# Weighing the values by groups of query blocks in a windowed-attention layer

### What is the reference?

```python
x = x + 0.5 * spectral(norm(x))            # sqrt((x@cos(theta+tn))^2 + (x@sin(phi+pn))^2)
n = norm(x)
# block on n:
l = layernorm(n, g1, b1)
q, k, v = rope(l @ wq), rope(l @ wk), l @ wv
mask = (j <= i) & (i - j <= 128)
probs = softmax(where(mask, q k^T * HEAD_DIM ** -0.5, min))
h = n + (probs v) @ wo
l2 = layernorm(h, g2, b2)
x = x + h + (silu(l2 @ w1) * (l2 @ w3)) @ w2
x = x + 0.5 * spectral(norm(x))
```

### What does the change do?

`weigh` takes a group of blocks in place of a tile, by the new table `WEIGHED`: the groups are those of the scores, but block 12 is weighed with the last group. `COMPLETE` says how many groups must be weighed before a tile is whole. The products, their shapes and their number stay. Two `keep_warm` calls of one product each leave TensorE's list. The lists of all four engines are ordered anew; of these the diff below shows TensorE's attention part, and short parts of the others.

```diff
-LAST_GROUP = tuple(max(g for g, blocks in enumerate(GROUPS) if blocks[0] < TJ * (t + 1)) for t in range(TILES))
+WEIGHED = ((0, 1, 2, 3), (4, 5, 6), (7, 8, 9), (10, 11), (12, 13, 14, 15))
+COMPLETE = (1, 3, 4, 5)
...
-                act.wait_ge(weighed, QUADS * (t + 1))      # den_ln; normalise on DVE alike
+                act.wait_ge(weighed, QUADS * COMPLETE[t])
...
-            def weigh(t, i):
+            def weigh(g, i):
-                pe.wait_ge(turned, QUADS * LAST_GROUP[t] + i + 1)
-                if t == 0 and i == 0:
+                pe.wait_ge(turned, QUADS * g + i + 1)
+                if g == 0 and i == 0:
                     pe.wait_ge(vbd_ready, 4)
                     pe.wait_ge(ones_made, 1)
-                if t == 1 and i == 0:
+                if g == 1 and i == 0:
                     pe.wait_ge(rot_out[1], 3)
-                if t == 2 and i == 0:
+                if g == 2 and i == 0:
                     pe.wait_ge(vbd_ready, 8)
-                blocks = range(TJ * t, TJ * (t + 1))
                 for r in range(TJ + 1):
-                    for j in blocks:
+                    for j in WEIGHED[g]:
...
-                            ins = mm(CHAIN_BANK[t][part, ...
+                            ins = mm(CHAIN_BANK[j // TJ][part, ...
```

ScalarE at the start and VectorE around groups 2 to 4:

```diff
             turned_x(0)
+            turned_x(1)
             sines()
...
             square()
             x_ln(0)
-            turned_x(1)
             x_exp(0)
...
             turn2(1, 2)
-            normalise(0)
             maximum(2, 0)
             maximum(2, 1)
             maximum(2, 2)
             maximum(2, 3)
-            residual(0)
+            normalise(0)
             turn2(2, 0)
             turn2(2, 2)
-            h_stats_(0)
             maximum(3, 0)
             maximum(3, 1)
             maximum(3, 2)
+            residual(0)
             maximum(3, 3)
+            h_stats_(0)
+            turn2(3, 0)
             normalise(1)
-            turn2(3, 0)
             turn2(3, 2)
             maximum(4, 0)
-            residual(1)
             maximum(4, 1)
             maximum(4, 2)
+            residual(1)
+            normalise(2)
+            h_stats_(1)
             maximum(4, 3)
-            h_stats_(1)
-            normalise(2)
             turn2(4, 0)
```

More of the change, by code:

```diff
@@ L319, in power_2 @@
                 g.tensor_tensor(mag[:, 1, t], sq[:, 1, t, 0:P], sq[:, 1, t, P:2 * P], ALU.add).then_inc(z_pool_2, 1)
+            ones_columns()
             power(1)
@@ L325, in _ @@
             rope_one(0)
-            ones_columns()
             rope_one(1)
             residual_input(0)
+            residual_sum(0)
+            residual_input(1)
             norm2(0)
-            residual_input(1)
+            residual_sum(1)
             residual_input(2)
+            residual_input(3)
             norm2(1)
-            residual_input(3)
-            residual_sum(0)
-            residual_sum(1)
             gate(0)
@@ L503, in _ @@
             square(1)
+            x_exp(1)
             yn_ln(0)
-            x_exp(1)
             yn_exp(0)
             mag_ln(1)
+            square(2)
             mag_exp(1)
-            square(2)
             normedT(0)
             x_ln(2)
+            y_ln(0)
+            mag_ln(2)
             yn_ln(1)
+            x_exp(2)
             yn_exp(1)
-            mag_ln(2)
             mag_exp(2)
-            x_exp(2)
-            normedT(1)
             split_heads(0, 0)
@@ L520, in _ @@
             split_heads(0, 2)
+            y_ln(1)
+            normedT(1)
             yn_ln(2)
             yn_exp(2)
-            y_ln(0)
-            spread_values(0, 0)
+            y_exp(0)
             exp(0, 0)
             exp(0, 1)
+            exp(0, 2)
             normedT(2)
             split_heads(1, 0)
-            exp(0, 2)
             split_heads(1, 1)
@@ L533, in _ @@
             exp(0, 3)
+            spread_values(0, 0)
             spread_values(0, 1)
-            y_exp(0)
             spread_values(0, 2)
@@ L539, in _ @@
             split_heads(2, 1)
+            split_heads(2, 2)
             exp(1, 0)
-            split_heads(2, 2)
             exp(1, 1)
             exp(1, 2)
+            split_heads(2, 3)
             exp(1, 3)
-            split_heads(2, 3)
+            y_ln(2)
+            spread_values(1, 0)
+            spread_values(1, 1)
+            spread_values(1, 2)
             den_ln(0)
-            spread_values(1, 0)
+            exp(2, 0)
             den_exp(0)
[L549 to L552, removed]
             exp(2, 1)
             exp(2, 2)
-            y_ln(2)
             exp(2, 3)
-            spread_values(1, 1)
-            spread_values(1, 2)
-            h_ln(0)
             spread_values(1, 3)
-            den_ln(1)
-            den_exp(1)
-            h_exp(0)
+            y_exp(1)
+            attn_T(0)
             exp(3, 0)
             exp(3, 1)
+            exp(3, 2)
+            den_ln(1)
+            exp(3, 3)
+            den_exp(1)
+            h_ln(0)
             y_exp(2)
-            exp(3, 2)
-            exp(3, 3)
+            h_exp(0)
             attn_T(1)
             normed2T(0)
-            exp(4, 0)
             den_ln(2)
             den_exp(2)
+            exp(4, 0)
             exp(4, 1)
             h_ln(1)
+            exp(4, 2)
             h_exp(1)
-            exp(4, 2)
             attn_T(2)
@@ L597, in _ @@
             sigmoid_out(2)
+            turned_x2(0)
             sigmoid_exp(3)
-            turned_x2(0)
             sigmoid_ln(3)
+            turned_x2(1)
             sigmoid_out(3)
             square_2(0)
-            turned_x2(1)
             x2_exp(0)
-            turned_x2(2)
[L606 to L611, removed]
+            x2_ln(1)
+            x2_exp(1)
+            mag2_ln(0)
+            square_2(1)
+            mag2_exp(0)
+            x2_ln(2)
+            turned_x2(2)
+            mag2_ln(1)
             turned_x2(3)
-            x2_ln(3)
+            mag2_exp(1)
             x2_exp(2)
             square_2(2)
-            mag2_ln(1)
+            x2_ln(3)
             square_2(3)
             mag2_ln(2)
-            mag2_exp(1)
+            x2_exp(3)
             mag2_exp(2)
             mag2_ln(3)
-            x2_exp(3)
             mag2_exp(3)
@@ L734, in normalise @@
             def normalise(t):
-                dve.wait_ge(weighed, QUADS * (t + 1))
+                dve.wait_ge(weighed, QUADS * COMPLETE[t])
                 oT = CHAIN_BANK[t][:, 0:HEADS * (HD + 1)].rearrange("p (h e) -> p h e", h=HEADS)
@@ L796, in _ @@
             x1_stats_(0)
+            norm1(0)
             x_stats_(2)
-            norm1(0)
             x1_(1)
             x1_stats_(1)
+            rotate(0, 0)
+            rope_first(0)
             norm1(1)
-            rotate(0, 0)
             rotate(0, 1)
-            rope_first(0)
+            last_heads(3)
             rope_first(1)
             x1_(2)
-            last_heads(3)
             x1_stats_(2)
-            rotate_both()
             maximum(0, 0)
@@ L812, in _ @@
             maximum(0, 2)
+            rotate_both()
             maximum(0, 3)
@@ L862, in _ @@
             norm2(3)
+            sum_x2(0)
             clamp_up(2)
-            sum_x2(0)
             x2_stats_(0)
@@ L867, in _ @@
             clamp_up(3)
+            sum_x2(1)
             gate(2)
             weight_up(3)
-            sum_x2(1)
+            x2_stats_(1)
+            gate(3)
             sum_x2(2)
-            gate(3)
-            x2_stats_(1)
             x2_stats_(2)
             sum_x2(3)
+            x3_(0)
             x2_stats_(3)
-            x3_(0)
             power_2(2)
+            x3_(1)
             power_2(3)
-            x3_(1)
             x3_(2)
@@ L1025, in weigh @@
                             at = FIRST_ENDS[j] - BQ * (j + 1 - key) if j < TJ else j * WIN + r * BQ
-                            ins = mm(CHAIN_BANK[t][part, VC * i:VC * (i + 1)], prob_T[:, i, at:at + BQ], v_heads[:, key, i, :],
+                            ins = mm(CHAIN_BANK[j // TJ][part, VC * i:VC * (i + 1)], prob_T[:, i, at:at + BQ], v_heads[:, key, i, :],
                                      start=(key == max(j - TJ, 0)), stop=(r == TJ), skip_group_check=True)
@@ L1076, in _ @@
             keep_warm(2, S3)
-            centred_x()
             turned_x(1)
             keep_warm(1, S3)
+            centred_x()
             spectral_first()
@@ L1087, in _ @@
             spectral(2)
+            normedT(0)
+            project(0, 0)
             mask(0, 0)
             mask(0, 1)
-            normedT(0)
+            project(0, 1)
             mask(0, 2)
-            project(0, 0)
-            project(0, 1)
             normedT(1)
             mask(0, 3)
+            mask(1, 0)
+            score(0)
             project(1, 0)
             project(1, 1)
-            score(0)
+            shift(0, 0)
             values(0)
-            values(1)
-            shift(0, 0)
@@ L1102, in _ @@
-            mask(1, 0)
```

(71 more changed lines are left out.)

### What does the profiler show before the change?

The page is one execution under the profiler, slowest core; times in us unless marked ns, Lnnn a source line. Parts: engine busy times, 40 slices in busy tenths (PEclk is TensorE's granted clock), DMA queues, the critical chain, the costliest instruction groups (busy, mean ns, idle before and its releaser), DMA issues.

```text
span 61.9 us, 2451 instructions; the slowest of 8 cores (60.8 to 61.9 us)
## 1 busy us (share of the span) xinstructions
PE 51.3 (83%) x1018; PEld 37.3 (60%) x1018; DVE 46.9 (76%) x127; ACT 44.7 (72%) x134; POOL 17.4 (28%) x38
## 2 busy tenths in 40 slices
PE   0798869496999799999899899869999999999100
PEld 0233636175877586694579467669797989864000
DVE  1229318659799889979999999957989897886540
ACT  2503998999459999782993991329489799889930
POOL 5700042130292080630000590003921942023000
PEclk9999999999999999999999999999999999999985
DMA  0576979300000000000000000000000000000112
GB/s 0 98 234 109 175 215 369 138 0 0 16 0 0 0 0 16 0 0 11 0 0 0 11 0 11 0 0 11 0 0 11 0 11 0 0 0 0 42 58 69
DMA packets 1722, 2.48 MB, mean 40 GB/s; under 512 B 176, under 2 KB 1200, under 8 KB 1712
## 3 DMA queue, kind: packets, MB, share of 16 engines
q1 hardware_dynamic: 1568, 2.07, 12.6%
q10 hardware_dynamic: 144, 0.26, 1.6%
HBM read 2.07 MB, written 0.26 MB: 38 GB/s over the span
## 4 chain that ended last, share of the span: by engine, by line
PE 48%; ACT 22%; DVE 15%; DMA 6%; issue 4%; ACTq 0%; DVEq 0%
PE ps L1026 8%; PE ps L994 7%; PE ps L1005 7%; DVE nmax L718 6%; ACT mag L346 6%; DMA raw<-angles 6%; PE ps L1047 5%; PE ps L1055 4%; DVE prob_T L732 4%; PE ps L940 4%; PE ps L1061 4%; ACT sq L346 3%; ACT rstd L346 3%; ACT ln_var L346 2%; PE ps L953 2%
## 5 line engine op out<-in xcount | busy, mean ns | idle before, releaser
L346 ACT ACTIVATE prob<-ps 128x480 f32<-128x480 f32 (+1 forms) x20 | 11.0, 552 | 3.0 <-PE ps L1005 2.7
L718 DVE TENSOR_REDUCE nmax<-ps 128x3 fp32r<-128x480 f32 (+2 forms) x24 | 11.6, 547 | 0.6 <-PE ps L994 0.5
L1005 PE MATMUL ps<-nmax,ident_r 128*128 128x480 f32 (+2 forms) x24 | 9.1, 414 | 0.5
L732 DVE STREAM_TRANSPOSE prob_T<-prob 128x960 f32<-128x960 f32 x7 | 8.2, 1175 | 0.7 <-ACT prob L346 0.6
L1026 PE MATMUL ps<-v_heads,prob_T 128*32 128x36 f32 x560 | 7.6, 202 | 0.7 <-issue 0.7
L1026 PEld LDWEIGHTS ps<-v_heads,prob_T 128*32 128x32 f32 x560 | 6.3, 110 | 2.5 <-issue 2.0
L890 PE MATMUL ps<-ident_b 128*128 128x512 bf16 x14 | 5.9, 505 | 1.9 <-POOL ident_b L250 1.9
L346 ACT ACTIVATE ln_var<-mv,const_col 128x1 f32<-128x1 f32 (+1 forms) x17 | 4.9, 290 | 1.9 <-DVE mv L639 1.9
L994 PE MATMUL ps<-rope,q_heads 32*128 32x160 f32 (+4 forms) x128 | 5.6, 304 | 0.4 <-ACT q_heads L346 0.3
L1005 PEld LDWEIGHTS ps<-nmax,ident_r 128*128 128x128 f32 x24 | 4.1, 188 | 2.8 <-DVE nmax L718 2.0
L940 PE MATMUL ps<-n1T,qkv_sb 128*128 128x128 f32 (+1 forms) x24 | 4.6, 327 | 1.2 <-ACT n1T L346 1.2
(11 more groups left out here) (100 smaller groups left out, 110.0 us busy)
## 6 DMA issues: line engine op xcount, KB each, us to landing
late_sb<-late SPq DMA_DIRECT2D x1, 640.0 KB, 7.2
cos_sin<-tables SPq DMA_DIRECT2D x1, 512.0 KB, 6.1
qkv_sb<-qkv SPq DMA_DIRECT2D x1, 358.0 KB, 3.8
raw<-angles ACTq DMA_DIRECT2D x1, 256.0 KB, 3.5
out<-x SPq DMA_DIRECT2D x4, 64.0 KB, 1.6
xt<-x SPq DMA_DIRECT2D x2, 64.0 KB, 3.3
xt<-x SPq DMA_DIRECT2D x1, 128.0 KB, 3.6
```

The costliest lines, as they stand in the source:

```text
L346: return nc.scalar.activation(*a, **k)
L718: ins = v.tensor_reduce(nmax[:, g, i, m:m + n], src, AX, ALU.max, negate=True)
L732: v.transpose(prob_T[:, i:i + 2, at:at + n], prob[:, i:i + 2, 0:n]).then_inc(turned, 2)
L1005: ins = mm(dst, ident_r[:, :], nmax[:, g, i, m:m + n].unsqueeze(2).to_broadcast([P, n, cs]), start=False, stop=True, skip_group_check=True)
```

### What were the times without the change?

| what | before |
|---|---|
| time, median of 3 runs (range) | 63.41 us (63.29 to 63.57) |
| time of the profiled execution | 63.65 us |
| its span on the slowest core | 61.9 us (cores 60.8 to 61.9) |
| PE busy | 51.3 us (83%) |
| DVE busy | 46.9 us (76%) |
| ACT busy | 44.7 us (72%) |
| POOL busy | 17.4 us (28%) |
| chain that ended last, by engine | PE 48%, ACT 22%, DVE 15%, DMA 6%, issue 4% |

### Did it help?

The edit cost 1.6% of the run time.

The changed kernel takes 64.29 us (median of 6 runs, 64.24 to 64.38) beside 63.30 us of the kernel before (6 runs, 63.05 to 63.57): a ratio of 1.0155 with a 95% interval of 1.0129 to 1.0181. It is slower by about 1.0 us.

What follows compares the result with a forecast made beforehand. VectorE's maxima and transposes were to set the pace from about 28 to 38 us, TensorE's order behind score(4). Terms of -1.0 + 0.4 - 0.2 = -0.8 us gave 62.6 us, range 61.7 to 63.7.

Steps and rivals of the forecast that it cites:

- the price of a smaller weighing: Behind score(4), weighing priced by blocks (0.25 us for two, 0.50 for four): 4.0 us shrinks to 3.0, gaining 1.0 us.
- The loss ahead of score(4): Weighings of three blocks among shifts of groups 2 and 3 hold up exponential and transpose: 0.4 us lost.
- The early shifts: Behind score(4), group 4's first two shifts stand next to each other, so the last transposes start over 1 us sooner.
- The issue gap: 0.72 us of "issue" on TensorE between the first two shifts behind score(4); it may go or come back elsewhere.
- Start and tail: New order at the kernel's start and in its tail: one copy of ScalarE leaves its chain, worth 0.2 us.
- The rival it named: Transposes of groups 2 and 3 delayed 0.6 us each, issue gaps eat the gain: about 64.0 us; slower had 0.18.

### Why was the prediction wrong?

The prediction was 62.6 us, with 64% for faster; measured were 64.29 us, 1.0 us slower than before.

**The main cause.** In the changed kernel nearly the whole chain that ends last runs over TensorE from about 26 to 46 us, where before VectorE had most of it from 28 to 35 us. Two parts of the change hold TensorE up, and either one left in alone keeps two thirds to four fifths of the loss. Weighing by groups makes 20 calls in place of 16 for the same products, and TensorE's busy time on that line goes from 7.6 to 9.7 us. Not all of that is the smaller calls: the new lists also break the calls into 15 stretches with other pieces between them, where there were 10. The new order behind score(4) puts two shifts of the last group behind all weighings and the projection. The four combinations, all with the change's order ahead of score(4), as ratios to the kernel before:

| | old order behind score(4) | new order behind score(4) |
|---|---|---|
| weighed by tiles | 1.0003 (0.9962 to 1.0045) | 1.0104 (1.0060 to 1.0147) |
| weighed by groups | 1.0124 (1.0079 to 1.0168) | 1.0155 (1.0129 to 1.0181) |

By their medians the two do not add up, though the intervals of the times leave room for it. The profiles say the same more clearly: from score(2) to the last output the kernel before takes 31.98 us and the changed one 32.96, with the order alone it is 32.82, with the groups alone 32.99, and with neither 32.25 (medians of eight cores). Both delay the same work: by groups TensorE comes to score(4) 0.90 us later than by tiles (36.99 against 36.09 us) and then has no pause behind it, where by tiles it arrives earlier and pauses (0.28 to 0.54 us on four of eight cores, beside 0.35 us of the chain that go to a copy in both).

**The step that failed: the price of a smaller weighing.** The prediction took a call's time as proportional to its blocks, 0.25 us for two and 0.38 for three, and so had the weighing behind score(4) shrink by 1.0 us. Measured are 0.45 us for two blocks, 0.45 for three and 0.50 for four, where a call stands between other pieces. On the four cores on which TensorE made no pause there before, all calls behind score(4) together took 3.71 to 3.73 us; after the change they took 3.52 to 3.53 us on all eight: the gain of 1.0 us was 0.2 us. Four blocks write four different groups of 32 partitions and their products run side by side, for 40 records of 0.20 us each take 0.50 us in all; with fewer blocks the five steps over the keys remain. The trace before already showed it: a call of tile 0, half the products in four steps, took 0.38 us. The Trainium skill, "TensorE: Matmul & The Clock Gate", section "Part 3: Packing small matmuls — row/col tiling", says that products in distinct column groups overlap and that one more adds about 4 ns. The runs agree in kind: a step with four products took 0.080 us and one with two 0.052 to 0.061 us, so one more, which is two records here, added about 0.010 to 0.014 us.

That the steps are all of it was not borne out: splitting a tile's call into halves back to back cost 0.12 us a call and not 0.4, which moved the time by a ratio of only 1.0026 (0.9996 to 1.0055). Standing alone has a price too. Four calls of four blocks in a row took 1.59 us and one alone 0.50; for three blocks it is 1.11 us for three in a row and 0.46 alone, for two 0.77 us for two in a row and 0.45 alone. So a further call in a row cost 0.32 to 0.36 us, and each stretch between other pieces about 0.13 us more.

**The loss ahead of score(4) was right in kind, too small in size.** The prediction named the weighings ahead of the shifts of group 2 and put 0.4 us on them. From score(2) to score(3) the kernel lost 1.09 us and won 0.54 us back before score(4). With the weighing put back to tiles, the same order brought score(4) 0.30 us before the old time: the grouping's share there is 0.90 us.

**The early shifts did not come.** The prediction read the two shifts of group 4, now beside each other, as an earlier start of the last transposes by over 1 us. That transpose came 1.01 us later (42.57 against 41.56 us, medians of eight cores). The first shift lost its place between the weighings, so two exponentials in a row follow both shifts, and a maximum that the new list puts off stands ahead of the transpose too. Put into the kernel before by itself, with every transpose in its old place, this order alone took 63.99 us, a ratio of 1.0091 (1.0059 to 1.0124); with two of TensorE's transposes moved as well it took 64.00 us, a ratio of 1.0064 (1.0034 to 1.0093). What the late shifts and the late maximum each cost was not measured apart.

**The issue gap was read from one core.** The 0.72 us of "issue" behind score(4) was on the slowest core; four of the eight cores had none. It is gone in the changed kernel, as hoped, but there was less of it to win.

**Start and tail gave nothing.** The prediction put 0.2 us on them, as one copy of ScalarE was to leave its chain; it now stands ahead of the sine. Score(0) did start 0.30 us earlier (15.14 us against 15.44, medians of eight cores), but score(1) 0.35 us later (21.30 against 20.95), and score(2) stands at 26.96 us against 26.91. Which of the moves between them lost it again was not tested. At the end the last output came 1.03 us later, about as much as the first transpose of group 4 did.

**The rival it named was nearest.** Delayed transposes of groups 2 and 3 for about 64.0 us was the way named to a slower time. They came 0.84 and 0.99 us later than before, but at score(4) only 0.60 us of that was left. The issue gaps that it expected in the shorter weighings did not come; what it lacked was the loss by the late shifts behind score(4).

### What carries over to other kernels?

Before small products are regrouped, the trace should be asked for the time of calls of several sizes: products that run side by side are priced by the steps in a row, so fewer of them beside each other save little, and each more call is paid nearly in full, the more so where it stands alone between other pieces. In a list whose end is set by two chains close together, one should look for the piece that feeds the other engine (here the shift that lets an exponential and a transpose start) and keep it early, even ahead of work that is ready. And where two changes each delay the same work, taking one back may show little; a run with both taken back belongs beside it.

### What did the runs show of the hardware that was not expected?

TensorE paused at the same place of its list, the 724th of its matmul records, in the last call for tile 2, with no semaphore in the profile to wait for: on four of eight cores before (0.16 to 0.72 us), and on all eight (0.18 to 0.98 us) when, in the kernel before, the first shift of the last group was moved behind the weighings and TensorE got there 2.92 us behind the start of score(4) in place of 3.42. In the changed kernel no core paused.

The traces show what goes with it. The page of the profile has a queue for instructions (q8, 8 packets, 0.13 MB), which brings pieces of 16 KB in the course of the span. In the seven kernels that weigh by tiles, on all 56 cores, that record starts 1.27 to 1.64 us after the fifth piece has landed; on 31 of them TensorE paused over 0.1 us before it, on the rest it got there at about that time anyway. In the three kernels that weigh by groups the fifth piece lands 2.7 to 3.9 us ahead of the 724th record, and none of 24 cores paused at it. So TensorE most likely waits there for its own instructions, and coming sooner wins nothing; as no run moved the loading, that is inferred and not shown.
